# Two attention layers on one core: new engine orders, native energies in stage 0, shift rows in q and k themselves

**Trace summary.** The page is one execution under the profiler, slowest core; times in us unless marked ns, Lnnn a source line. Parts: engine busy times, 40 slices in busy tenths (PEclk is TensorE's granted clock), DMA queues, the critical chain, the costliest instruction groups (busy, mean ns, idle before and its releaser), DMA issues.

```text
span 217.2 us, 3218 instructions
## 1 busy us (share of the span) xinstructions
PE 193.1 (89%) x1212; PEld 119.2 (55%) x1214; DVE 162.7 (75%) x161; ACT 160.2 (74%) x237; POOL 139.6 (64%) x80
## 2 busy tenths in 40 slices
PE   7697897979899999999899989998997999779392
PEld 2552222448465746665666666666655766547280
DVE  2499996659798888878896889687967791769802
ACT  2227797799799978997899789978999896592000
POOL 2000001597969966998689967996699789859200
PEclk9699999999999999999999999999999999999978
DMA  5862300093093007500660057004808001501011
GB/s 156 336 151 45 97 0 6 0 220 75 5 209 81 6 0 174 116 6 0 156 137 3 2 137 157 3 0 118 175 3 195 3 0 61 188 0 48 4 45 48
DMA packets 6143, 17.18 MB, mean 79 GB/s; under 512 B 1008, under 2 KB 1392, under 8 KB 6128
## 3 DMA queue, kind: packets, MB, share of 16 engines
q1 hardware_dynamic: 6128, 16.98, 31.1%
HBM read 2.69 MB, written 2.10 MB: 22 GB/s over the span
## 4 chain that ended last, share of the span: by engine, by line
PE 66%; DVE 24%; DMA 3%; ACT 3%; issue 2%; SPq 1%
PE out_psum L645 31%; DVE neg_max L484 7%; PE ring L621 7%; PE ring L598 7%; PE ring L587 6%; PE ring L573 6%; DVE masked_hi L453 4%; DVE qk L461 4%; PE out_psum L646 4%; DVE attn_hi L502 3%; DMA x_all<-x_in 2%; DVE v_lo L479 2%; PE out_psum L653 2%; DVE x_all L515 2%; DVE x_all L518 1%
## 5 line engine op out<-in xcount | busy, mean ns | idle before, releaser
L341 POOL TENSOR_TENSOR attn_lo<-attn,attn_hi 128x1024 fp32r<-128x1024 f32 x45 | 107.6, 2398 | 21.8 <-ACT attn_hi L395 19.4
L484 DVE TENSOR_REDUCE neg_max<-ring 128x1 f32<-128x1024 f32 x64 | 75.1, 1217 | 13.4 <-PE ring L600 13.1
L389 ACT ACTIVATE attn<-ring 128x1024 f32<-128x1024 f32 x64 | 62.9, 1024 | 20.3 <-PE ring L623 20.3
L370 ACT ACTIVATE ring<-ring,neg_max 128x1024 f32<-128x1024 f32 x64 | 69.9, 1092 | 9.5 <-DVE neg_max L484 9.5
L336 POOL TENSOR_SCALAR attn_hi<-attn 128x1024 fp32r<-128x1024 f32 x29 | 30.8, 1064 | 36.8 <-ACT attn L389 36.8
L645 PE MATMUL out_psum<-attn_hi,v_hi 64*128 64x512 f32 x96 | 30.9, 402 | 6.1 <-DVE x_all L518 6.1
L645 PE MATMUL out_psum<-attn,v 64*128 64x512 f32 x64 | 30.2, 591 | 1.2 <-issue 1.2
L646 PE MATMUL out_psum<-attn_hi,v_hi 64*128 64x512 f32 x96 | 30.9, 402 | 0.0
L646 PE MATMUL out_psum<-attn,v 64*128 64x512 f32 x64 | 30.2, 592 | 0.0
L646 PE MATMUL out_psum<-attn_hi,v_lo 64*128 64x512 f32 x96 | 30.2, 394 | 0.0
L645 PE MATMUL out_psum<-attn_hi,v_lo 64*128 64x512 f32 x96 | 30.2, 394 | 0.0
(11 more groups left out here) (53 smaller groups left out, 323.2 us busy)
## 6 DMA issues: line engine op xcount, KB each, us to landing
q_shifted<-qk SPq DMA_DIRECT2D x16, 256.0 KB, 4.8
k_twice<-qk SPq DMA_DIRECT2D x16, 256.0 KB, 5.4
qk_swapped<-qk SPq DMA_DIRECT2D x14, 256.0 KB, 3.4
out_dram<-x_all SPq DMA_DIRECT2D x8, 256.0 KB, 2.2
x_all<-x_in SPq DMA_DIRECT2D x3, 512.0 KB, 7.4
x_all<-x_in SPq DMA_DIRECT2D x2, 256.0 KB, 4.0
late<-late_in SPq DMA_DIRECT2D x1, 384.0 KB, 6.6
q_shifted<-shift_rows SPq DMA_DIRECT2D x16, 8.0 KB
```

The costliest lines, as they stand in the source:

```text
L341: nc.gpsimd.tensor_tensor(attn_lo[:, k - 1], attn[:, k], attn_hi[:, k - 1].bitcast(fp32), ALU.subtract).then_inc(lo_made["gpsimd"], 1)
L370: nc.scalar.activation(e[:], e[:], ACT.Exp, bias=neg_max[s % 2][:, i:i + 1], accum_out=row_sum[s % 2][:, i:i + 1]).then_inc(sum_made, 1)
L389: nc.scalar.activation(attn[:, k], ring_tile("ET", s, k)[:].rearrange("p (a n) -> p a n", a=2), ACT.Exp).then_inc(attn_made, 1)
L484: nc.vector.tensor_reduce(neg_max[s % 2][:, i:i + 1], ring_tile("E", s, i)[:], axis=AX.X, op=ALU.max, negate=True).then_inc(max_made, 1)
```

**Timings so far.**

| | before |
|---|---|
| time, median of 3 runs | 218.53 us (217.39 to 219.21) |
| profiled execution: time / span | 219.12 us / 217.2 us |
| TensorE (PE) busy | 193.1 us, 89% |
| VectorE (DVE) busy | 162.7 us, 75% |
| ScalarE (ACT) busy | 160.2 us, 74% |
| GpSimd (POOL) busy | 139.6 us, 64% |
| DMA moved | 17.18 MB |
| mean granted TensorE clock | 0.981 |

**Reference program.**

```python
# x: (4, 128, 32, 32) fp32; layer 0, then layer 1 on its result; n = 1024, 16 rows of q and k
q = jnp.einsum('rc,bcn->brn', Wq, xf) + bq[None, :, None]
k = jnp.einsum('rc,bcn->brn', Wk, xf) + bk[None, :, None]
v = jnp.einsum('oc,bcn->bon', Wv, xf) + bv[None, :, None]
energy = jnp.einsum('bri,brj->bij', q, k)
attn = jax.nn.softmax(energy, axis=2)
out = jnp.einsum('bcj,bij->bci', v, attn).reshape(b, c, h, w)
return gamma * out + x
```

**Patch.** The repeating lists are replaced by one written-out list for each engine; in TensorE's list each use names its PSUM tile, and it waits for the last reader of that tile. The product of a cut tile becomes two entries: PH (high attention with both parts of v) and PV (low attention with high v). GpSimd's cut becomes two entries, hi and lo; in the last stage VectorE no longer cuts tiles. Stage 0's energies read 16 rows of q and k in fp32, straight from the projection with its bias; the high and low parts of x and of the weights are gone, and stage 0's stacked q and k are made on GpSimd for ET only. q_shifted and k_twice are gone: the shift rows are written by DMA into qk and qk_swapped, after all energies of the stage, and there are three of each instead of two.

```diff
+PE_ORDER = """
+raw.0.0.0 raw.0.1.1 QK.1.0.2 E.0.6.0 E.0.4.1 warm.0.8 E.0.5.2 E.0.7.0 warm.0.2 E.0.3.1 warm.0.1 E.0.1.2 E.0.2.0
+warm.0.1 E.1.7.1 warm.0.4 E.0.0.2 E.1.5.0 warm.0.3 V.0.0.1 shift.0.1.2 warm.0.2 E.1.2.0 E.1.6.1 warm.0.2 QK.2.0.2
...
+PH.6.6 PV.6.5 PV.6.7 PV.6.4 PV.6.6 ET.7.6.2 ET.7.5.1 ET.7.7.0 ET.7.0.2 PH.7.1 PH.7.2 PH.7.3 PV.7.2 PV.7.1 PV.7.3
+PV.7.0 ET.7.4.2 PH.7.6 PH.7.5 PV.7.6 PH.7.4 PV.7.7 PV.7.5 PV.7.4
+"""
...
+DVE_ORDER = """
+mask.1.0 max.0.6 stack.1.0 max.0.4 max.0.5 max.0.7 max.0.3 max.0.1 max.0.2 max.1.7 max.0.0 max.1.5 v32.0.0 rows.0.1
...
-            def copy_qk(s):
-
-                sp.wait_ge(*stacked(s))
-                at_least(sp, et_mm, TILES * (s - 1))
-                a, q2, k2 = (t[s % 2][:].bitcast(fp32) for t in (qk, q_shifted, k_twice))
-                for half in (0, 64):
-                    sp.dma_start(q2[half:half + 64, :], a[0:64, :]).then_inc(twice[s % 2], 16)
-                    sp.dma_start(k2[half:half + 64, :], a[64:128, :]).then_inc(twice[s % 2], 16)
...
+            def place_shift(s, h):
+                tiles = tiles_of(s, h)
+                sp.wait_ge(shift_in_rows, nth_rows[s, h])
+                sp.wait_ge(swapped[s], 32)
+                if s > 0:
+                    sp.wait_ge(e_mm, all_of(nth_e, s))
+                for half, q_rows in zip((0, 64), qk_of(s)):
...
+            for h in range(2):
+                part = slice(h * HALF, (h + 1) * HALF)
+                pool.wait_ge(raw_made, h + 1)
+                nc.gpsimd.tensor_scalar(masked_hi0[:, part], qk_raw[:, part], weights[:, QK_SETS * P + MASK:QK_SETS * P + MASK + 1], 0.0,
+                                        ALU.mult, ALU.add).then_inc(raw_masked, 1)
+            pool.wait_ge(raw_masked, 2)
+            nc.gpsimd.tensor_tensor(qk[0][:], qk_raw[:], masked_hi0[:].bitcast(fp32),
+                                    ALU.subtract).then_inc(raw_stacked, 1)
...
+            def project_raw():
+                pe.wait_ge(weights_loaded, 16)
+                for h in range(2):
+                    part = slice(h * HALF, (h + 1) * HALF)
+                    pe.wait_ge(x0_loaded[h], 16)
+                    for n, made in ((LAYER0, raw_mm), (LAYER0_SWAPPED, raw_swapped_mm)):
+                        nc.tensor.matmul(ring_tile("raw", 0, n)[:, part], weights[:, n * P:(n + 1) * P],
+                                         x_all[:, 0, part], start=True, stop=True).then_inc(made, 1)
...
+                if s == 0:
+                    (q_over_k, k_over_q), deep = (qk_raw, swapped_raw), RD
+                    pe.wait_ge(raw_made, 2)
+                    pe.wait_ge(raw_swapped_made, 1 if i < SLOTS else 2)
+                else:
+                    (q_over_k, k_over_q), deep = qk_of(s), 64
+                    pe.wait_ge(swapped[s], 32)
                 wait_for_ring(pe, "E", s, i)
...
+            def times_v_high(s, k):
+                p, c = s % V_LIVE, 2 * PAIRS[k] - NATIVE
+                wait_for_out(s, k)
+                wait_for_hi(pe, s, k)
+                add_product(("PH", s, k), [(v[p][:, c + n], attn_hi[:, k - 1, n]) for v in (v_hi, v_lo) for n in range(2)])
```

More of the change, by code:

```diff
@@ L35 @@
 SHIFT_ROW = 3 * RD
-NATIVE = 2
 PAIRS = [0, 1, 2, 3, 1, 2, 3, 0]
 SLOTS = TILES // 2
+NATIVE = 2
+CUT = TILES - NATIVE
+RING = 3
+QK_LIVE = 3
+V_LIVE = 2
+WARM_UP = 10
+BY_HALVES = ()
+LAYER0, LAYER0_SWAPPED, QK_SETS = 0, 1, 2
+BIAS, SWAPPED_BIAS, GAMMA, MASK, SHIFT_MASK, HALF_SHIFT_MASK, COLUMNS = 0, 2, 3, 5, 6, 7, 8
+WV, BV, IDENTITY, LAYER1, LATE = 0, LAYERS, 2 * LAYERS, 2 * LAYERS + 2, 2 * LAYERS + 3
+PE_ORDER = """
+raw.0.0.0 raw.0.1.1 QK.1.0.2 E.0.6.0 E.0.4.1 warm.0.8 E.0.5.2 E.0.7.0 warm.0.2 E.0.3.1 warm.0.1 E.0.1.2 E.0.2.0
@@ new lines, with read @@
+"""
+SP_ORDER = """
+swap.0.0 swap.1.0 place.0.1 swap.2.0 place.1.1 swap.3.0 place.2.1 swap.4.0 place.3.1 swap.5.0 place.4.1 swap.6.0
+place.5.1 store.4.0 swap.7.0 store.4.1 place.6.1 store.5.0 store.5.1 place.7.1 store.6.0 store.6.1 store.7.0
+store.7.1
+"""
+def read(order):
+    uses = []
+    for word in order.split():
+        what, s, i, *tile = word.split(".")
+        uses.append((what, int(s), int(i), *(int(t) for t in tile)))
+    return uses
+PE_USES, ACT_USES, DVE_USES, POOL_USES, SP_USES = (
+    read(order) for order in (PE_ORDER, ACT_ORDER, DVE_ORDER, POOL_ORDER, SP_ORDER))
@@ L89 @@
[L89 to L127, removed]
+def layer(s):
+    return s // B
+def counts(uses, what):
+    return {use[1:3]: n + 1 for n, use in enumerate(use for use in uses if use[0] == what)}
 def build_attention_layers(nc, x_in, weights_in, late_in, out):
@@ L193, in build_attention_layers @@
         max_twice, log_made, shift_mm = sem("max_twice"), sem("log_made"), sem("shift_mm")
-        shift_hi_made, shift_in_rows, shift_placed = sem("shift_hi_made"), sem("shift_in_rows"), sem("shift_placed")
+        shift_masked_made, shift_in_rows = sem("shift_masked_made"), sem("shift_in_rows")
+        shift_placed = [[sem(f"shift_placed{s}_{h}") for h in range(2)] for s in range(STAGES)]
         et_mm, attn_made = sem("et_mm"), sem("attn_made")
-        hi_made = {engine: sem(f"hi_made_{engine}") for engine in ("vector", "scalar", "gpsimd")}
@@ L197, in build_attention_layers @@
-        lo_made = {engine: sem(f"lo_made_{engine}") for engine in ("vector", "gpsimd")}
-        x_half_made, pv_mm, x_made, stored = sem("x_half_made"), sem("pv_mm"), sem("x_made"), sem("stored")
+        hi_made = {engine: sem(f"hi_made_{engine}") for engine in ("scalar", "gpsimd")}
+        lo_made = sem("lo_made")
+        pv_mm, x_half_made, x_made, stored = sem("pv_mm"), sem("x_half_made"), sem("x_made"), sem("stored")
         block = ctx.enter_context(nc.Block())
-        def at_least(engine, semaphore, value):
-            if value > 0:
-                engine.wait_ge(semaphore, value)
@@ L207, in layer @@
-        def layer(s):
-            return s // B
-        def hi_on(s, k):
[L212 to L229, removed]
@@ L230, in build_attention_layers @@
-        lo_turns = {"vector": [(s, k) for what, s, k in in_order(DVE_FIRST, DVE_STEP)
-                               if what == "cut" and lo_on(s, k) == "vector"],
-                    "gpsimd": [(s, k) for what, s, k in in_order(POOL_FIRST, POOL_STEP)
-                               if what == "cut" and lo_on(s, k) == "gpsimd"]}
-        def wait_for_hi(engine, s, k):
-            by = hi_on(s, k)
-            engine.wait_ge(hi_made[by], hi_turns[by].index((s, k)) + 1)
-        def wait_for_lo(engine, s, k):
-            by = lo_on(s, k)
-            engine.wait_ge(lo_made[by], lo_turns[by].index((s, k)) + 1)
@@ L244, in build_attention_layers @@
[L244 to L270 removed]
+        nth_e, nth_et, nth_pv = (counts(PE_USES, what) for what in ("E", "ET", "PV"))
@@ new lines, in build_attention_layers @@
+        nth_qk, nth_v, nth_shift = (counts(PE_USES, what) for what in ("QK", "V", "shift"))
+        nth_max, nth_finish = counts(DVE_USES, "max"), counts(DVE_USES, "finish")
+        nth_mask, nth_stack = counts(DVE_USES, "mask"), counts(DVE_USES, "stack")
+        nth_v32, nth_v_lo, nth_rows = (counts(DVE_USES, what) for what in ("v32", "v_lo", "rows"))
+        nth_sum, nth_attn = counts(ACT_USES, "sum"), counts(ACT_USES, "attn")
+        nth_log, nth_v_hi = counts(ACT_USES, "log"), counts(ACT_USES, "v_hi")
@@ new lines, in build_attention_layers, with all_of @@
+        nth_hi = {"scalar": counts(ACT_USES, "hi"), "gpsimd": counts(POOL_USES, "hi")}
+        nth_lo = counts(POOL_USES, "lo")
+        def all_of(nth, s, indices=range(TILES)):
+            return max(nth[s, i] for i in indices)
+        def hi_on(s, k):
+            return next(engine for engine, nth in nth_hi.items() if (s, k) in nth)
+        def wait_for_hi(engine, s, k):
+            engine.wait_ge(hi_made[hi_on(s, k)], nth_hi[hi_on(s, k)][s, k])
+        ring_uses = [use for use in PE_USES if len(use) == 4]
@@ new lines, in ring_tile, with wait_for_ring @@
+        def ring_tile(what, s, i):
+            return next(ring[use[3]] for use in ring_uses if use[:3] == (what, s, i))
+        def wait_for_ring(engine, *use):
+            n = next(n for n, other in enumerate(ring_uses) if other[:3] == use)
+            earlier = [other for other in ring_uses[:n] if other[3] == ring_uses[n][3]]
+            if not earlier:
+                return
+            what, s, i, _tile = earlier[-1]
+            if what == "ET":
+                engine.wait_ge(attn_made, nth_attn[s, i])
+            elif what == "E":
+                engine.wait_ge(sum_made, nth_sum[s, i])
+            elif what == "V":
+                engine.wait_ge(v32_made, nth_v32[s, 0])
+            elif what == "QK":
+                engine.wait_ge(qk_made, nth_stack[s, 0])
+            elif what == "raw":
+                engine.wait_ge(raw_made if i == 0 else raw_swapped_made, 2)
+            else:
+                engine.wait_ge(shift_in_rows, nth_rows[s, i])
@@ new lines, in qk_of, with tiles_of, both, max_column @@
```

(158 more changed lines are left out.)

389 lines of the change are left out of this document (165 added, 224 removed), and 10 rows, old and new, of tables (PE_FIRST, PE_STEP).

**Effect.** New time over old: 0.9538, so faster.

| | before | after |
|---|---|---|
| time, median of 4 runs | 218.87 us (217.39 to 220.05) | 209.54 us (206.97 to 211.0) |
| profiled execution: time / span | 219.12 / 217.2 us | 209.16 / 207.3 us |
| TensorE busy | 193.1 us | 194.2 us |
| VectorE / ScalarE busy | 162.7 / 160.2 us | 145.2 / 160.6 us |
| GpSimd busy | 139.6 us | 155.7 us |

The ratio is 0.9538, 95% interval 0.9424 to 0.9652: faster. It is taken from the means and leaves out the run of 211.0 us, whose granted clock was lowest (0.966).

A forecast was written before the change was run, and what follows sets the result against it. The prediction took the order of operations, not one full engine, to set the stage. Middle -7 us, start -3, copies 0 and end -0.5 summed to -10.5 us from 218.5 us: 208 us predicted, range 201 to 215.

The forecast's parts named there:

- No engine is full, so the order sets the stage, and about 1 us comes back in each of seven: Middle of the kernel: a stage takes 22.17 us with no engine full; about 1 us back in each of seven stages, -7 us.
- The high product is parted from the low one, so that TensorE no longer waits for GpSimd inside a product: Middle stages: parting the products removes TensorE's waits for GpSimd inside a product; counted within the -7 us, no separate size.
- -3 us at the start, since the cuts go, and the dearer fp32 energies cost nothing, since VectorE's maxima pace them: Start, stage 0: energies could begin near 9.5 us, not after stacking ends at 14.2; -3 us counted of 4.7 us.
- The copies that go ran beside other work, 0 us: Copies the change removes: they ran beside other work, so dropping them was put at 0 us.
- GpSimd takes over three tiles of the last stage from VectorE, -0.5 us net: End: GpSimd takes 9.3 us of work, VectorE's slow casts leave the path; -0.5 us net.
- The way to the other side: Last stages end on GpSimd with 9.3 us added, middle gives nothing, start -3 us: 225 us; slower by over 1%: 0.05.

**Why the prediction came out right, and where its steps were off.**

**The main cause.** The kernel got faster through the new orders of the engines. With the new data layout kept and the old orders put back it took 225.88 us, 3.2% more than before the change. The two can be taken apart with stage 0's energies run over 64 rows instead of 16 (the added rows are zero on one side), which keeps TensorE's clock from falling at the start: with the old orders 220.87 us, with the new orders 204.54 us, so the orders are worth -16.33 us. The layout (stage 0's fp32 energies, no copies, shift rows in place) costs 2.45 us (220.87 against 218.42 for the kernel before on the same chip), and the fall of the clock that the 16-row energies bring costs 5.00 us (209.54 against 204.54 with 64 rows; with the old orders 225.88 against 220.87, the same). The three add up to -8.88 us; measured were -9.33 (218.87 to 209.54). These are medians of runs that spread by about 4 us in the changed kernel, so half a microsecond between sum and measurement means nothing. "The orders" is all of the new lists together; only their split of the products and VectorE's cuts were tried apart.

The forecast was -10.5 us, and it came close partly by luck: the start gave less than was forecast, the last stage more, and the largest single loss, the clock, was in no term.

**No engine is full, so the order sets the stage, and about 1 us comes back in each of seven: held on average.** The four middle stages went from 22.17 to 21.26 us. From the end of stage 0 to the end of the last one 8.31 us came back, against -7 and -0.5 forecast for middle and end. But it was not 1 us in each: stages 3 and 6 became 0.4 and 0.2 us longer, and the last alone gave 3.26. The engines are fuller in the middle: from 65 to 140 us ScalarE's busy time went from 66.40 to 69.65 us and GpSimd's from 62.94 to 65.34.

**The high product is parted from the low one, so that TensorE no longer waits for GpSimd inside a product: only half right.** TensorE's waits before the change name no low part at all. Splitting alone, in the old order, made the kernel 1.1% slower (223.38 against 220.87 us); undoing it alone in the new order made it 237.61 us. The new order needs the split, but by itself the split gained nothing.

**-3 us at the start, since the cuts go, and the dearer fp32 energies cost nothing, since VectorE's maxima pace them: the step that failed.** The traces show -1.6 us at the end of stage 0 (the start of VectorE's last finishing step for it, 65.43 us instead of 67.05). The energies did begin 3.3 us sooner (10.98 us instead of 14.26). But VectorE did not pace them, and their higher cost, put at nothing, was not hidden. It shows with the new layout, the old orders and a clock of 1.00: there the maxima come every 1.60 us, each waiting for TensorE, against 1.14 us before the change, and stage 0 ends at 67.39 us, 0.3 later than before. So the missing cuts, with the dearer energies in their place, gave nothing. The new orders gained 6.6 us there (60.77 us with 64 rows), and the clock, which the prediction did not have, took 4.66 us back (65.43 us): from 24 to 30 us VectorE was busy 2.77 of 6 us and TensorE all 6, at a clock of 0.52. At a clock of 1.00, with 64 rows, VectorE was busy 5.05 us and TensorE, its warm-up products included, still all 6.

**The copies that go ran beside other work, 0 us: held.** 7.9 MB less were moved, and with the old orders a middle stage took 22.4 us, no less than before.

**GpSimd takes over three tiles of the last stage from VectorE, -0.5 us net: the sign fits; the size is not shown.** The last stage lost 3.26 us in all. In the kernel before, VectorE's finishing step of the first half started only at 203.88 us, though TensorE's last product for it had ended at 201.75, because cuts stood ahead of it; TensorE then waited 3.7 us, and its clock was 0.81 in that stretch. After the change TensorE waits 1.5 us there and the clock is 1.00. With VectorE's cuts put back in the new orders, the last stage took 17.83 us instead of 16.18 in the trace, TensorE waited 2.1 us and its clock fell again, to 0.63. That would be half of the 3.26 us, but the run times (209.62 to 212.39 us with the cuts back, 206.97 to 211.0 without) do not resolve it; which part of the new order brings the rest wasn't tried. GpSimd's busy time rose by 16.1 us and not by 9.3, in part because it also does stage 0's stacking now.

**The way to the other side** (GpSimd becomes the end of the last stages, 225 us) was half real: GpSimd did become the engine the end hangs on, 24.83 of 25 us busy from 165 us, 31% of the chain of waits. It was no loss, since the new order feeds it better: its idle time until ScalarE had a high part ready fell from 19.4 to 4.4 us.

**What to carry to other kernels.**

When no engine is full, compare orders with the data layout held fixed, and a layout with the orders held fixed: here one was worth -16.33 us and the other +2.45 us, and only their sum was visible. When work is taken away ahead of a step, ask what paces that step once it can begin sooner: here a head start of 2.8 us was gone by the end of stage 0, as the step had become dearer. After any change of what TensorE does in a stretch, look at its granted clock there, even if it is never idle. Here a split of an operation paid only in an order that used the gap it opens.

**What the hardware showed that was not expected.**

The granted clock fell from 1.00 to 0.5 while TensorE was never idle in the records: 6.00 of 6.00 us busy in both windows from 18 to 30 us. A mean of 0.52 is nearly all at the lower of the two levels, 1.2 of 2.4 GHz. With the same number of instructions of the same columns over 64 rows instead of 16 it stayed at 1.00. It was so in every kernel tried: the four with 16 rows show a lowest window of 0.50 to 0.52 between 18 and 30 us, the three with 64 rows 1.00. The Trainium skill, TensorE: Matmul & The Clock Gate, section "What's actually happening", says that the clock follows how busy TensorE has been lately. By that rule a TensorE busy all the time should have kept its clock; this trace shows that busy in the records is not enough, and the measurement decides. What exactly the chip looks at was not tried.

VectorE's cast of a 128x1024 tile depends on its neighbour. In the kernel before it took 2.55, 2.69 and 2.88 us, each overlapping one of GpSimd's subtractions. In the new orders with VectorE's cuts put back it took 0.68 us twice, with GpSimd idle, and 1.34 us once, beside a subtraction. The kernel before shows all three on VectorE's timeline:

```profile
187.51 2.55 DVE L502 CAST attn_hi<-attn 128x1024 fp32r<-128x1024 f32 x1 [0.66 <-ACT attn L389]
...
195.24 2.69 DVE L502 CAST attn_hi<-attn 128x1024 fp32r<-128x1024 f32 x1
197.96 1.95 DVE L506 TENSOR_TENSOR attn_lo<-attn,attn_hi 128x1024 fp32r<-128x1024 f32 x1
199.83 2.88 DVE L502 CAST attn_hi<-attn 128x1024 fp32r<-128x1024 f32 x1
202.74 1.22 DVE L506 TENSOR_TENSOR attn_lo<-attn,attn_hi 128x1024 fp32r<-128x1024 f32 x1
```

And GpSimd's subtractions at the same times:

```profile
187.10 2.40 POOL L341 TENSOR_TENSOR attn_lo<-attn,attn_hi 128x1024 fp32r<-128x1024 f32 x1
...
192.71 4.67 POOL L341 TENSOR_TENSOR attn_lo<-attn,attn_hi 128x1024 fp32r<-128x1024 f32 x2 [3.20 <-ACT attn_hi L395]
...
198.92 3.24 POOL L341 TENSOR_TENSOR attn_lo<-attn,attn_hi 128x1024 fp32r<-128x1024 f32 x1
```

They end at 189.50, 197.38 and 202.16 us, and each cast ends 0.55 or 0.56 us after one of them. So the casts look less slow than held back until GpSimd's instruction is over, to take their usual time then. The subtractions beside the first two casts took the usual 2.3 to 2.4 us; the third took 3.24, and it had begun beside VectorE's subtraction of 1.95 us, so it is not shown that a cast slows them.

The Trainium skill, GPSIMD Engine Reference, section "Specifications", lists the SBUF interfaces as shared with VectorE, with contention for some of its instructions. These traces agree, at up to four times the duration of the cast.
